# A third buffer for the queries' rope rows, and three changed steps in the schedule of an attention loop

**Profiler page.** The page is one execution under the profiler, slowest core; times in us unless marked ns, Lnnn a source line. Parts: engine busy times, 40 slices in busy tenths (PEclk is TensorE's granted clock), DMA queues, the critical chain, the costliest instruction groups (busy, mean ns, idle before and its releaser), DMA issues. The chain is left out here.

```text
span 1060.6 us, 25165 instructions
## 1 busy us (share of the span) xinstructions
PE 936.3 (88%) x8627; PEld 816.9 (77%) x8627; DVE 867.1 (82%) x2277; ACT 755.9 (71%) x1635; POOL 618.3 (58%) x689
## 2 busy tenths in 40 slices
PE   5999999897889888888898889889888898899887
PEld 4788888886778777777787778677767786788776
DVE  6878796666898788878977898788879869988877
ACT  3454545555788778868886798679777867888774
POOL 4324245554864686478557845875587468645530
PEclk9999999999999999999999999999999999999989
DMA  9586755223679758976896689678957985889774
GB/s 316 169 261 193 226 165 176 79 81 80 125 146 179 139 118 166 186 135 115 176 180 122 131 165 189 106 147 168 185 106 146 170 171 107 160 140 177 141 145 91
DMA packets 414927, 163.81 MB, mean 154 GB/s; under 512 B 348880, under 2 KB 400976, under 8 KB 414800
## 3 DMA queue, kind: packets, MB, share of 16 engines
q1 hardware_dynamic: 413888, 161.81, 72.2%
q10 hardware_dynamic: 912, 0.39, 0.1%
HBM read 46.01 MB, written 16.78 MB: 59 GB/s over the span
## 5 line engine op out<-in xcount | busy, mean ns | idle before, releaser
L1331 DVE CUSTOM_DVE_ANT_0 probs<-bank,mask 128x128 f32<-128x128 f32 (+3 forms) x512 | 243.7, 486 | 76.3 <-PE bank L313 71.3
L1280 ACT ACTIVATE probs<-probs,neg_max 128x128 f32<-128x128 f32 (+3 forms) x512 | 280.7, 560 | 26.9 <-DVE neg_max L1331 24.0
L1362 DVE SCALAR_TENSOR_TENSOR split<-probs,split 128x768 f16<-128x768 f32 x252 | 236.1, 937 | 0.0
L313 PE MATMUL bank<-keyt_h,qt_h 128*128 128x256 f32 (+2 forms) x384 | 151.0, 393 | 76.3 <-DVE qt_l L307 66.0
L1294 ACT ACTIVATE split<-probs 128x768 f16<-128x768 f32 x252 | 186.4, 740 | 0.0
L293 POOL TENSOR_TENSOR qt<-rope_rows,rope_swap 64x512 f32<-64x512 f32 x64 | 106.3, 1661 | 106.7 <-DVE qt_l L307 104.3
L313 PEld LDWEIGHTS bank<-keyt_h,qt_h 128*128 128x128 f32 x384 | 73.0, 190 | 108.2 <-DVE qt_l L307 91.7
L280 POOL TENSOR_TENSOR rope_rows<-rope_rows,cos_turned 128x512 f32<-128x512 f32 x64 | 98.8, 1543 | 97.2 <-DVE qt_l L307 78.5
L1469 PE MATMUL bank<-lat,turned 128*128 128x65 f16 (+1 forms) x3840 | 141.6, 194 | 2.9 <-issue 2.4
L1469 PEld LDWEIGHTS bank<-lat,turned 128*128 128x128 f16 x3840 | 126.7, 98 | 9.9 <-issue 4.8
L313 PE MATMUL bank<-keyt_l,qt_h 128*128 128x256 f32 (+2 forms) x384 | 130.4, 340 | 0.0
(11 more groups left out here) (146 smaller groups left out, 2411.6 us busy)
## 6 DMA issues: line engine op xcount, KB each, us to landing
w_in<-in_L_ffn_w SPq DMA_DIRECT2D x16, 1024.0 KB, 6.7
rope_swap<-rope_rows SPq DMA_DIRECT2D x256, 64.0 KB, 2.3
xs<-xt_scratch SPq DMA_DIRECT2D x28, 256.0 KB, 3.2
x_in<-in_L_attn_hidden_states SPq DMA_DIRECT2D x8, 512.0 KB, 5.1
z_scratch<-z SPq DMA_DIRECT2D x16, 256.0 KB, 3.3
gate<-z_scratch SPq DMA_DIRECT2D x16, 256.0 KB, 3.2
aside<-in_L_attn_hidden_states SPq DMA_DIRECT2D x16, 256.0 KB, 3.2
out<-gate SPq DMA_DIRECT2D x16, 256.0 KB, 2.6
```

Of the source, the lines that this page charges most:

```text
L313: ins = pe.matmul(ps, a, w, start=(first and i == 0), stop=(last and i == 2))
L1280: act.activation(span, span, ACT.Exp, scale=-1.0, bias=neg_max[:, t:t + 1]).then_inc(s_probs, 1)
L1331: dve.tensor_tensor_reduce(out=probs[:, h % 2, home(t)], in0=score_bank[s % 2][:, 0:N], in1=mask[:, SEQ - N:SEQ], scale=-SCALE, scalar=-NE ...
L1362: dve.scalar_tensor_tensor(split[:, h % 2, 1, cols], probs[:, h % 2, cols], P_SCALE, split[:, h % 2, 0, cols], ALU.mult, ALU.subtract).the ...
```

**Timings so far.**

| quantity | before |
|---|---|
| median of 3 runs | 1061.42 us (1059.04 to 1062.7) |
| profiled execution | 1062.4 us, its span 1060.6 us |
| TensorE busy | 936.3 us (88%) |
| VectorE busy | 867.1 us (82%) |
| ScalarE busy | 755.9 us (71%) |
| GpSimd busy | 618.3 us (58%) |
| DMA queue of the kernel's transfers | 72.2% of 16 engines' span |
| first and last start of a `qt_l` (128 of them, one for each head) | 237.6 us and 1041.4 us |
| ScalarE idle ahead of its copy of the rope rows | 126.0 us, of it 104.4 us until GpSimd's additions into `qt` |

**Task.**

```python
xn = layernorm(x)                                  # (8, 512, 256)
q  = rmsnorm(xn @ q_a_w.T) @ q_b_w.T               # 16 heads of 128 nope + 64 rope
c_kv, k_rope = split(xn @ kv_a_w.T)                # 64 + 64
kv = rmsnorm(c_kv) @ kv_b_w.T                      # k_nope, v
q_rope, k_rope = rotate(q_rope), rotate(k_rope)    # x * cos + rotate_half(x) * sin
s  = softmax(causal(q @ k.T * scale)) @ v          # per batch and head
s  = s @ o_w.T
g  = silu(ffn(xn))                                 # 8 experts, width 1024, exact gelu
out = x + s * g
```

**Change tried.** The rope rows and their swapped copy have three homes in place of two (pair n uses home n mod 3; the third is a new tile of the attention part), with a semaphore for each home, and ScalarE's copy for pair n waits for the additions of pair n - 3 in place of n - 2. The first two latent jobs of a batch go from steps 5 and 13 to 9 and 17. The high and the low parts of the queries are made one step sooner on ScalarE and on VectorE.

```diff
-LATENT_STEPS, FLIP_STEPS = (5, 13, 21, 29), (19, 27, 35, 39)
+LATENT_STEPS, FLIP_STEPS = (9, 17, 21, 29), (19, 27, 35, 39)
...
-QUERY_H, QUERY_L = -3, -1
+QUERY_H, QUERY_L = -4, -2
...
+def rope_home(keep, n):
+
+    if n % 3 == 2:
+        return keep["third_rows"][:, 0, :], keep["third_rows"][:, 1, :]
+    return keep["rope_rows"][:, n % 3, :], keep["rope_swap"][:, n % 3, :]
...
-            sp.dma_start(keep["rope_swap"][a:a + half, n % 2, :], keep["rope_rows"][b:b + half, n % 2, :]) \
-                .then_inc(keep["s_swapped"][n % 2], 16)
+            sp.dma_start(swap[a:a + half], rows[b:b + half]) \
+                .then_inc(keep["s_swapped"][n % 3], 16)
...
-    rows, swap = keep["rope_rows"][:, n % 2, :], keep["rope_swap"][:, n % 2, :]
+    rows, swap = rope_home(keep, n)
     if n >= 2:
 
         engine.wait_ge(keep["s_queries_split"], 2 * (n - 1))
-    engine.wait_ge(keep["s_swapped"][n % 2], 4 * 16 * (n // 2 + 1))
+    engine.wait_ge(keep["s_swapped"][n % 3], 4 * 16 * (n // 3 + 1))
...
+    keep["third_rows"] = sb("third_rows", [P, 2, SEQ])
...
                 pair = PAIRS * b + at
-                act.wait_ge(keep["s_queries_turned"], pair - 1)
+                if pair > 2:
+                    act.wait_ge(keep["s_queries_turned"], pair - 2)
                 ins = copy_rope(act, keep, ps, pair)
```

More of the change, by code:

```diff
@@ L129, in build @@
                      "latents_scaled", "latents_hi_made", "query_products", "queries_turned", "queries_hi_made",
-                     "queries_split", "first_turned", "latents_split", "rope_rows_swapped_even", "rope_rows_swapped_odd"):
+                     "queries_split", "first_turned", "latents_split", "rope_rows_swapped_0", "rope_rows_swapped_1",
+                     "rope_rows_swapped_2"):
             keep["s_" + name] = ctx.enter_context(nc.semaphore(name))
-        keep["s_swapped"] = keep["s_rope_rows_swapped_even"], keep["s_rope_rows_swapped_odd"]
+        keep["s_swapped"] = [keep[f"s_rope_rows_swapped_{home}"] for home in range(3)]
         with ExitStack() as early:
@@ L284, in add_rotated @@
 def add_rotated(engine, keep, copied, n):
-    rows, swap, qt = keep["rope_rows"][:, n % 2, :], keep["rope_swap"][:, n % 2, :], keep["qt"]
+    (rows, swap), qt = rope_home(keep, n), keep["qt"]
     engine.wait_ge(*copied)
@@ L364, in copy_rope @@
 def copy_rope(act, keep, ps, n):
-    return act.copy(keep["rope_rows"][:, n % 2, :], ps[:, :])
+    return act.copy(rope_home(keep, n)[0], ps[:, :])
 def copy_nope(act, keep, ps, n):
```

**Outcome.** Change in run time: +1.0%.

The changed kernel takes 1071.85 us (median; 1066.97 to 1073.31), the kernel before 1060.57 us in the same rounds. The ratio is 1.010, with a 95% interval of 1.0067 to 1.0132: the change costs about 11 us. I had forecast 1039 us.

What follows compares the result with a forecast made beforehand. No engine was taken as full: TensorE (88% busy) and VectorE (82%) wait for each other in turn, and the ring stops once a batch. The sum was 1061 - 22 - 4 - 3 + 7 = 1039 us, range 1026 to 1053.

Steps and rivals of the forecast that it cites:

- the earlier low part: `qt_l` on VectorE only moves from behind the step's widest reduction to ahead of it, ending at the same time: 3 us gained.
- The stop once a batch: In the attention loop, GpSimd's latent tile waits for the earlier batch's mixing, delaying additions, ScalarE and VectorE: 22 us back.
- the other waits of ScalarE for the additions: ScalarE's remaining waits for GpSimd's additions, some 12 us a batch, shrink but mostly hide slack: another 4 us gained.
- both links: GpSimd's latents waiting for the last head's mixing, and ScalarE's rope copy waiting for the additions; the change removes both.
- The crowding of two latent jobs in one pair: Latents at steps 17 and 21 overfill one pair on GpSimd, so additions come late: about 1 us a batch, 7 lost.
- The strongest way to a slower end: Crowding plus earlier high and low parts makes ScalarE and VectorE wait 5 us in seven batches: 1068 us; slower: 0.05.

**Why the prediction was wrong.**

I forecast 1039 us, 1026 to 1053, and it took 1071.85 us.

**The main cause of the measured outcome is the queries' low part (`qt_l`) one step sooner on VectorE.** Before, GpSimd's rope work waited for its end (34 times ahead of an addition, 31 times ahead of a multiplication). From its new place it releases that work sooner, or no longer holds it (34 additions waited for ScalarE's copy of the nope rows instead, 6 for `qt_l`), and it falls beside VectorE's low parts of the probabilities (`split`). Both of those engines' instructions read two operands from SBUF, and in the trace VectorE's then stands until GpSimd's has ended: 122 of 252 start under a running rope instruction where 29 did, and their line grew from 236.1 to 292.7 us. With the queries' parts put back and all else as changed, the kernel took 1028.28 us, so that they cost 43.6 us on top of a gain of 33 us by the rest: that is the net loss of 11 us. With the high part put back and only the low part early, it took 1071.79 us. With GpSimd's rope work cut to 16 of 512 columns, the early parts cost 3.2 us (999.52 against 996.36 us). With nothing moved but GpSimd made to wait until the narrower split was through, the changed kernel fell to 1046.08 us.

**The step that failed** is the one on the earlier low part. I argued that it merely moves from behind the widest reduction to ahead of it in a serial row on VectorE that ends at the same time, and gave it a gain of 3 us. For the order on VectorE taken alone, next to nothing is right: with GpSimd's rope work cut to 16 columns the early parts made a difference of 3.2 us, a loss and within the spread of the runs. But I priced its place on its own engine and not what it releases. GpSimd's waits for `qt_l` before the change (104.3 us ahead of an addition, 78.5 us ahead of a multiplication, on lines that I had read) said that it set GpSimd's pace. I took them for slack, and they held GpSimd to a place in the round in which it seldom ran beside a `split`. The term of 3 us gained measured 43.6 us lost.

**The stop once a batch** was read rightly and priced too low. I took out 22 us for it and 4 us for the other waits of ScalarE for the additions; the third home and the later latents without the earlier parts give 33 us (1028.28 against 1061.27 us before). The later latents alone give 9.4 us, because the stop moves to the pair in which two latent jobs now crowd (one pair went from 14.2 to 18.3 us). The third home gives the remaining 23.6 us. I had said that the change takes out both links, and not that the later latents without the third home gain less than a third. The third home without the later latents was not measured.

**The crowding of two latent jobs in one pair** I priced at 7 us of loss, through late additions. With two homes the crowding shows as that moved stop. With three homes and the late parts that pair takes 13.6 us, where it took 14.2 us before, and in the changed kernel the waits from 260 to 1060 us show none of ScalarE, VectorE or TensorE for GpSimd's additions. In the changed kernel the pair takes 15.5 us or more, with VectorE's instructions blocked there as elsewhere. So no loss through late additions is on record; whether the crowding adds to the blocking was not measured.

**The strongest way to a slower end**, as I put it, was a wait of ScalarE and VectorE for late additions, for 1068 us. The time comes near, but by another way: no engine was seen waiting for late additions, and VectorE is not idle longer; it is busy 934.7 in place of 867.1 us, standing within its instructions. That the time comes near 1068 us is chance.

**What stays open.** Holding GpSimd back gave 25.8 of the 43.6 us. Nearly all of the other 17.8 us also go through GpSimd's wide work, as the kernels with 16 columns show, but how they divide is not settled: 28 wide splits were still blocked and GpSimd began later. Nor is the clock's own part of the loss measured. From the mean granted clocks of the profiled executions (0.984 in the changed kernel, 0.994 with the queries' parts put back) TensorE lost 17.0 and 6.2 us of full speed; by my estimate the clock then explains at most 11 of the 40 us between these two executions, and some 20 us between others of them (0.975 against 0.994). Of the six half-speed stretches from 290 to 1000 us in the changed kernel, five came behind a wait of TensorE of 1.8 to 2.4 us for the row maxima, with a blocked VectorE instruction ahead of it; so there the clock's part is a consequence of the blocking. Fifteen other such waits in that stretch, of 1.8 us or more, were not followed by half speed, and why is not shown. Other waits do it as well: the kernel with only the later latents also has six stretches there, with only 31 splits that start under a rope instruction; four of them came behind a wait of TensorE of 1.92 us for ScalarE's stopped copy, two behind one of 1.80 and 2.51 us for `qt_l`.

**What to carry to other kernels.**

Before moving an instruction, ask what its semaphore releases on other engines, and where in the round their work will then land; a wait of an engine off the critical path can be the very thing that keeps it out of the way (here a wait more on GpSimd made the changed kernel 25.8 us faster). Where VectorE instructions with both inputs in SBUF run beside GpSimd, look at the mean duration of such a line before and after: a line that grows with the same count and shape is waiting inside itself, and no list of waits shows it. When a change has several parts, an unmeasured 3 us part can hide a 33 us gain, so the parts are to be timed one by one.

**What the runs showed of the hardware that I had not expected.**

- The blocking is all or nothing, and exact: a VectorE instruction that makes the low part of 512 columns of the probabilities and starts while GpSimd's rope instruction runs ends 0.55 us after it, one of 768 columns 0.81 to 0.82 us, however long it has stood. The longest took 2.06 us for work of 0.95 us. The profile counts the standing as busy time.
- A wait of TensorE for 2.35 us (1.05 of 3.20 us busy) was followed by 3.4 us at half the clock. Not every such wait is: of twenty of 1.8 us or more between 290 and 1000 us, five were. The changed kernel with a mean clock of 0.984 took 1066.97 us, and with 0.975 to 0.977 it took 1071.39 to 1073.31 us.
